# Two sums of a fused transformer block moved from GpSimd to VectorE, and its token operands, residual, weight loads and flag reordered

**Profile.** The page is one execution under the profiler, slowest core; times in us unless marked ns, Lnnn a source line. Parts: engine busy times, 40 slices in busy tenths (PEclk is TensorE's granted clock), DMA queues, the critical chain, the costliest instruction groups (busy, mean ns, idle before and its releaser), DMA issues.

```text
span 2524.7 us, 41233 instructions
## 1 busy us (share of the span) xinstructions
PE 2296.3 (91%) x15268; PEld 2106.4 (83%) x15268; DVE 1781.4 (71%) x3259; ACT 1470.5 (58%) x2705; POOL 1070.9 (42%) x1298
## 2 busy tenths in 40 slices
PE   8349999999999999999999999999999999999997
PEld 3338888889888888988898888889888888888887
DVE  5776777777777777777777777777777777777632
ACT  7335665555666565556655665665556566656544
POOL 1113544444444444444444444444444445444333
PEclk9578999999999999999999999999999999999998
DMA  7111111111111111101111110111111011111100
GB/s 235 43 33 57 34 38 46 46 46 29 38 34 38 46 46 46 41 27 39 33 46 46 46 45 22 46 31 41 46 46 46 25 43 33 38 46 38 38 22 9
DMA packets 93917, 110.36 MB, mean 44 GB/s; under 512 B 57872, under 2 KB 70288, under 8 KB 93712
## 3 DMA queue, kind: packets, MB, share of 16 engines
q1 hardware_dynamic: 90544, 96.13, 13.1%
q10 hardware_dynamic: 3168, 11.54, 1.5%
HBM read 95.05 MB, written 12.58 MB: 43 GB/s over the span
## 4 chain that ended last, share of the span: by engine, by line
PE 58%; DVE 13%; issue 11%; POOL 7%; DMA 6%; ACT 5%; DVEq 0%; POOLq 0%; ACTq 0%
PE bank L1471 32%; PE wide L1471 27%; DMA wcs<-w_cs 6%; POOL ha L595 4%; ACT L668 2%; DVE Vt L1138 1%; ACT gt L828 1%; DVE kk L1271 1%; DVE vw L1175 1%; DVE e L1213 1%; POOL kk L587 1%; DVE kk L1274 1%; DVE e L1220 1%; DVE x L1284 1%; DVE V L1134 1%
## 5 line engine op out<-in xcount | busy, mean ns | idle before, releaser
L595 POOL TENSOR_TENSOR ha<-gt,ha 128x256 fp32r<-128x256 f32 x512 | 433.5, 856 | 791.9 <-ACT gt L828 457.0
L1471 PE MATMUL wide<-ha,W_h 128*128 128x256 f32 x4096 | 546.5, 286 | 7.7 <-POOL ha L595 7.6
L1471 PE MATMUL wide<-hb,W_h 128*128 128x256 f32 x4096 | 546.2, 289 | 3.4 <-POOL hb L595 3.4
L1471 PEld LDWEIGHTS wide<-hb,W_h 128*128 128x128 f32 x4096 | 514.6, 190 | 12.5 <-POOL hb L595 4.1
L1471 PEld LDWEIGHTS wide<-ha,W_h 128*128 128x128 f32 x4096 | 508.8, 188 | 18.3 <-POOL ha L595 13.2
L668 ACT ACT_TABLE_LOAD x295 | 378.5, 1283 | 5.3
L1471 PE MATMUL bank<-hx,W 128*128 128x256 f32 x2048 | 320.3, 304 | 11.2 <-DVE gt L1306 8.7
L1471 PE MATMUL bank<-xn,wcs 128*128 128x256 f32 x1024 | 252.9, 390 | 70.6 <-DVE vw L1175 47.7
L1471 PEld LDWEIGHTS bank<-hx,W 128*128 128x128 f32 x2048 | 284.1, 202 | 24.6 <-DVE gt L1306 13.9
L1471 PEld LDWEIGHTS bank<-xn,wcs 128*128 128x128 f32 x1024 | 187.1, 192 | 111.8 <-DVE vw L1175 59.8
L828 ACT ACTIVATE gt<-wide,prm 128x256 f32<-128x256 f32 x512 | 246.4, 481 | 38.8 <-POOL hb L595 21.5
(11 more groups left out here) (233 smaller groups left out, 3414.4 us busy)
## 6 DMA issues: line engine op xcount, KB each, us to landing
wcs<-w_cs SPq DMA_DIRECT2D x128, 512.0 KB, 4.1
st<-h ACTq DMA_DIRECT2D x16, 512.0 KB, 4.5
cin<-c_in SPq DMA_DIRECT2D x64, 128.0 KB, 2.8
out<-hres SPq DMA_DIRECT2D x32, 256.0 KB, 4.4
tpq<-tg_later SPq DMA_DIRECT2D x4, 896.0 KB, 4.2
pq<-tpq SPq DMA_DIRECT2D x64, 52.0 KB, 2.4
st<-w ACTq DMA_DIRECT2D x6, 512.0 KB, 5.5
pq<-tpq SPq DMA_DIRECT2D x64, 32.0 KB, 2.2
```

The lines of the kernel that those rows point to most:

```text
L595: eng.tensor_tensor(split_to(u, 1), gt[:, u % 2], split_to(u, 0), ALU.subtract).then_inc(*c_pool.step(f"l{u}"))
L1471: return eng.matmul(out_, w, x, start=start, stop=stop, **kws)
```

**Timings so far.**

- measured, median of 3: 2523.51 us
- profiled execution, its own time: 2526.51 us
- its span: 2524.7 us
- TensorE matmuls busy: 2296.3 us, 91%
- VectorE busy: 1781.4 us, 71%
- ScalarE busy: 1470.5 us, 58%
- GpSimd busy: 1070.9 us, 42%
- mean granted TensorE clock: 0.967 of full speed
- `wcs<-w_cs` loads: 128 of 512 KB, 4.1 us to landing

**Reference program.**

```python
K = 2.0 * einsum('chn,hnl->chl', C_term, exp(log_dA[:, :, None] * arange(L))).real   # tokens h
# attention part: WKV recurrence, then channel mix
kvr = layernorm(x, g1, b1) @ W_tm; k, v, r = split(kvr, 3)
k = k*tmk + x_prev*(1-tmk); v = v*tmv + x_prev*(1-tmv); r = sigmoid(r*tmr + x_prev*(1-tmr))
y = wkv(time_decay, time_first, k, v)      # log-sum-exp recurrence over the tokens
x1 = x + r*y
xn = layernorm(x1, g2, b2)
kk = (xn @ W_cm)*cmk4 + xp4*(1-cmk4)       # 256 -> 1024
rr = sigmoid(xn*cmr + xp*(1-cmr))
attn = x1 + rr * (square(relu(kk)) @ W_cp) # 1024 -> 256
h = layernorm(x + attn)
# FFN: 256 -> 1024 (two), 1024 -> 1024 twice, 1024 -> 256
g = silu(tlin(h, w1, s1)) * tlin(h, w2, s2); g = gelu(tlin(g, h1)); g = gelu(tlin(g, h2))
out = layernorm(h + tlin(g, w3))
```

**Modification.**

- `d2 = k - m` of the WKV and `xx = x + x1` are made by VectorE (`wkv_max`, `b_xx`) and no longer by GpSimd.
- `g_v`, three VectorE operations for each half of the next chunk's token operands: the first half goes from between the k and v mixes to behind `wkv_bb`; the second half from behind `b_res` to behind `b_center3`.
- `b_res` goes ahead of the scan `aa`, and `wkv_aa` is split for it.
- A quarter of the channel-mix weights is loaded in two transfers, `W_cm` (`load_m`, released by the `cm` product two quarters earlier) and `W_cp` (`load_q`, released by the `cp` product).
- In step 1 the flag is gathered before `pass_part(3, 0)` and set before `pass_part(3, 2)`; TensorE's part of it goes ahead of `cm1`.

```diff
-        wcs = sb("wcs", [P, 2, 2, 2 * C])
+        wcs = sb("wcs", [P, 2, 2, 2, C])
...
-            def load_s(n, i):
+            def by_kind(i):
+                return w_cs[i].rearrange("p (m k x) -> p k m x", m=2, k=2)
+
+            def load_m(n, i):
+
+                if i >= 2:
+                    after(eng, b_pe, f"cm{i - 2}", n)
+                else:
+                    after(eng, b_pe, f"cm{i + 2}", n - 1)
+                eng.dma_start(wcs[:, i % 2, 0], by_kind(i)[:, 0]).then_inc(ld_m[i % 2], 16)
+
+            def load_q(n, i):
 
                 if i >= 2:
                     after(eng, b_pe, f"cp{i - 2}", n)
                 else:
                     after(eng, b_pe, f"cp{i + 2}", n - 1)
-                eng.dma_start(wcs[:, i % 2].rearrange("p m x -> p (m x)"), w_cs[i]).then_inc(ld_s[i % 2], 16)
+                eng.dma_start(wcs[:, i % 2, 1], by_kind(i)[:, 1]).then_inc(ld_q[i % 2], 16)
...
-            def a_d2(n, p):
-
-                after(eng, a_vec, "m", n)
-                eng.tensor_tensor(cur(e2[:, 0]), cur(kw[:]), cur(mw[:]), ALU.subtract).then_inc(*a_pool.step("d2"))
...
-            def b_xx(n, p):
-                after(eng, b_vec, "lo", n - 1)
-                if isinstance(n, int) and n == 0:
-                    eng.wait_ge(put_t[0], 32)
-                eng.tensor_tensor(win(x2[:]), cur(xw[:, p]), cur(x1w[:, p]), ALU.add).then_inc(*b_pool.step("xx"))
...
                     eng.scalar_tensor_tensor(cur(half(e1[:, 0], h)), prv(half(mw[:], h)), col("w", h), cur(half(mw[:], h)),
                                              ALU.add, ALU.subtract).then_inc(*a_vec.step(f"d1{h}"))
+                eng.tensor_tensor(cur(e2[:, 0]), cur(kw[:]), cur(mw[:]), ALU.subtract).then_inc(*a_vec.step("d2"))
                 eng.tensor_copy(e2[:, 0, :, 0], sw[:, :, NT]).then_inc(*a_vec.step("sc"))
...
+            def b_xx(n, p):
+                after(eng, a_vec, "x1s", n)
+                after(eng, b_vec, "lo", n - 1)
+                if isinstance(n, int) and n == CH - 1:
+                    after(eng, o_vec, "fix", 0)
+                eng.tensor_tensor(win(x2[:]), cur(xw[:, p]), cur(x1w[:, p]), ALU.add).then_inc(*b_vec.step("xx"))
...
                 if second:
+                    gather_flag()
                     pass_part(3, 0)
                 if B:
                     b_relu(n - 1, 0)
                 if A:
                     a_mix(n, 0)
-                if A and more(n):
-                    g_v(n + 1, 0)
                 if A:
                     a_mix(n, 1)
...
                 if B:
                     b_relu(n - 1, 1)
+                    b_xx(*b)
                 if A:
                     wkv_max(*a)
...
                 if second:
+                    set_flag()
                     pass_part(3, 2)
                 if A:
                     wkv_bb(*a)
+                if A and more(n):
+                    g_v(n + 1, 0)
                 if B:
                     b_relu(n - 1, 3)
...
                 if A:
+                    wkv_new(*a)
+                if B:
+                    b_res(*b)
+                if A:
                     wkv_aa(*a)
                 if first:
                     pass_part(2, 4)
-                if B:
-                    b_res(*b)
+                if A:
+                    wkv_gap(*a)
+                if B:
+                    b_center3(*b)
                 if A and more(n):
                     g_v(n + 1, 1)
-                if A:
-                    wkv_gap(*a)
-                if B:
-                    b_center3(*b)
...
                     pass_part(4, 4)
-                    set_flag()
```

More of the change, by code:

```diff
@@ L250, in build @@
         ld_0 = sem("ld_0")
-        ld_s = [sem("ld_s0"), sem("ld_s1")]
+        ld_m = [sem("ld_m0"), sem("ld_m1")]
+        ld_q = [sem("ld_q0"), sem("ld_q1")]
         ld_p = [sem(f"ld_p{i}") for i in range(RING)]
@@ L274, in build @@
         o_act = Line(sem("o_act"), ["x", "sq", "rstd", "sig"])
-        a_pool = Line(sem("a_pool"), ["sum", "sum_sq", "d2"])
+        a_pool = Line(sem("a_pool"), ["sum", "sum_sq"])
         a_pe = Line(sem("a_pe"), ["tok0", "tok1", "mean", "var", "kvr0", "kvr1", "kvr2"])
@@ L279, in build @@
         a_vec = Line(sem("a_vec"), ["xc", "nt", "nv", "ny", "xn", "xg0", "xg1", "k0", "k1", "v0", "v1", "r0", "r1",
-                                    "mc", "m", "d10", "d11", "sc", "s", "bb", "dl0", "dl1",
+                                    "mc", "m", "d10", "d11", "d2", "sc", "s", "bb", "dl0", "dl1",
                                     "mn", "mx", "ev", "ac", "aa", "n1", "n2", "y", "ry", "x1", "x1s"])
-        b_pool = Line(sem("b_pool"), ["sum", "sum_sq", "xx", "sum3", "sum_sq3"])
+        b_pool = Line(sem("b_pool"), ["sum", "sum_sq", "sum3", "sum_sq3"])
         b_pe = Line(sem("b_pe"), ["mean", "var", "cm0", "cm1", "cp0", "cm2", "cp1", "cm3", "cp2", "cp3",
@@ L286, in build @@
         b_vec = Line(sem("b_vec"), ["xc", "nt", "nv", "ny", "xn", "xg0", "xg1", "r0", "r1"]
-                     + [s for i in range(4) for s in (f"k{2*i}", f"k{2*i+1}", f"q{i}")]
+                     + [s for i in range(4) for s in (f"k{2*i}", f"k{2*i+1}", f"q{i}") + ("xx",) * (i == 1)]
                      + ["rv", "x2", "xc3", "nt3", "nv3", "ny3", "h", "hi", "lo"])
@@ L466, in stages @@
                 if has("B", n) and not (isinstance(n, int) and n == 1):
-                    load_s(n - 1, 0)
-                    load_s(n - 1, 1)
+                    load_m(n - 1, 0)
+                    load_m(n - 1, 1)
+                    load_q(n - 1, 0)
+                    load_q(n - 1, 1)
                 if isinstance(n, int) and n == 2 and lows:
@@ L471, in stages @@
                 if has("C", n) and lows:
-                    send_low(n - 2, c_pe.steps[:c_pe.steps.index("h21")])
+                    send_low(n - 2, c_pe.steps[:c_pe.steps.index("k7")])
                 if has("B", n):
-                    load_s(n - 1, 2)
+                    load_m(n - 1, 2)
+                if has("C", n) and lows:
+                    send_low(n - 2, ["k7"])
+                if has("B", n):
+                    load_m(n - 1, 3)
+                if has("C", n) and lows:
+                    send_low(n - 2, ["h20"])
+                if has("B", n):
+                    load_q(n - 1, 2)
                 if has("C", n) and lows:
@@ L477, in stages @@
                 if has("B", n):
-                    load_s(n - 1, 3)
+                    load_q(n - 1, 3)
                 if has("D", n):
@@ L490, in _ @@
             load_a(0)
-            load_s(0, 0)
-            load_s(0, 1)
+            load_m(0, 0)
+            load_m(0, 1)
+            load_q(0, 0)
+            load_q(0, 1)
             stages(0, 0)
@@ L648, in stages @@
                 lows(n, 8, 16)
-                if A:
-                    a_d2(*a)
-                if B:
-                    b_xx(*b)
                 lows(n, 16, 18)
@@ L728, in a_x @@
                 after(eng, a_pe, "tok1", n)
-                after(eng, b_pool, "xx", n - 2)
+                after(eng, b_vec, "xx", n - 2)
                 src = bank[S_A][:].rearrange("p (t c b) -> p c t b", c=CT, b=NB)
@@ L754, in a_exp @@
                 eng.activation(cur(e1[:, 0]), cur(e1[:, 0]), ACT.Exp).then_inc(*a_act.step("d1"))
-                after(eng, a_pool, "d2", n)
+                after(eng, a_vec, "d2", n)
                 eng.activation(cur(e2[:, 0]), cur(e2[:, 0]), ACT.Exp).then_inc(*a_act.step("d2"))
@@ L1209, in wkv_bb, with wkv_new @@
                 eng.tensor_scalar(cur(e1[:, 0]), cur(e1[:, 1]), 0.0, None, ALU.min).then_inc(*a_vec.step("mx"))
-            def wkv_aa(n, p):
+            def wkv_new(n, p):
                 after(eng, a_act, "ef2", n)
@@ L1214, in wkv_aa @@
                 eng.tensor_copy(e2[:, 0, :, 0], aw[:, :, NT]).then_inc(*a_vec.step("ac"))
+            def wkv_aa(n, p):
                 after(eng, a_vec, "ac", n)
@@ L1281, in b_res @@
                                          ALU.mult).then_inc(*b_vec.step("rv"))
-                after(eng, b_pool, "xx", n)
                 after(eng, b_vec, "rv", n)
@@ L1333, in d_out, with gather_flag @@
                                          ALU.mult).then_inc(*d_vec.step("o"))
-            def set_flag():
+            def gather_flag():
                 eng.wait_ge(w_nz, NPIECE)
@@ L1342, in set_flag @@
                                   ALU.not_equal).then_inc(w_nz, 1)
+            def set_flag():
                 eng.wait_ge(fl_sum, 1)
@@ L1442, in stages @@
                     pass_part(2, 4)
-                if B:
-                    b_res(*b)
-                if A and more(n):
-                    g_v(n + 1, 1)
                 if A:
@@ L1450, in stages @@
                     b_center3(*b)
+                if A and more(n):
+                    g_v(n + 1, 1)
                 if second:
@@ L1604, in b_cm @@
                     after(eng, b_vec, f"k{2 * i - 3}", n)
-                eng.wait_ge(ld_s[i % 2], 32 * n + 16 * (i // 2 + 1))
```

(12 more changed lines are left out.)

**Predicted.** TensorE was taken to set the pace at 73.15 us a step; removed waits of 47.7 + 22.8 + 10 + 31 x 0.8, 105 us, plus about 4 us (flag), less 10 us for new waits, gave 2425 us, between 2408 and 2452 us.

**After the run.** Run time went down by 3.2%.

The kernel takes 2443.57 us, the median of 4 runs (2438.96 to 2446.55), against 2525.36 us of the kernel before on the same chip: a ratio of 0.9676, 95% interval 0.9655 to 0.9697, so 82 us less. The profiled span went from 2524.7 to 2444.8 us.

The account below looks back on a forecast made before the run.

Parts of the forecast that it names:

- the last low parts: Last two FFN products' wait for GpSimd's low parts, about 1.3 us a step: most goes, 0.5 us of wait kept.
- Main cause, foreseen: Second channel-mix product's 1.62 us wait for the v mix, behind three token-operand operations: goes whole, 47.7 us in the sum.
- Weights: Fourth channel-mix product's 0.33 us wait for weights: goes as the load is released some 8 us earlier, 22.8 us in the run.
- New waits: Waits that appear newly after the change: an allowance of 10 us taken off the gain.
- The two operations moved to VectorE: VectorE takes two more operations of about 0.7 us each, but d1's pair shortens from 3.08 to about 0.9 us: counted even.
- the sum: TensorE's waits removed: 47.7 + 22.8 + 10 + 31 x 0.8, that is 105 us, and about 4 us from the flag.
- The flag: Third variance no longer stands behind the flag's 12.8 us wait: about 4 us gained, as VectorE's table work stays.
- The feared side: Halved loads with shorter rows land 5 us later than 4.1 us, cp2 and cp3 wait: about 2535 us; slower: chance 0.03.
- the 0.3 us before the third variance: Third layer norm's variance waits 0.32 us for GpSimd; the earlier residual and centring remove it.

**Why the prediction held, and which of its steps did not.**

The kernel went from 2525.36 to 2443.57 us. That lies in the predicted range of 2408 to 2452 us, 19 us above the point of 2425 us. One step of the prediction failed, that of the last low parts; three more were of the wrong size or had the wrong cause; and one effect was not in the sum and worked the other way. That the range held is in part luck.

- **Main cause, foreseen.** TensorE stood 1.62 us in each of 30 steps because VectorE made three token-operand operations between the k mix and the v mix. With these operations alone put back there the kernel took 2481.0 us, which gives back 37 us of the 82 us gained, and TensorE's wait for the v mix was 47.7 us again, to the tenth the value before the change.
- **Weights: wrong in cause, and near in size by luck.** I took 22.8 us for them, by the earlier release of the loads. The waits went, but not for that reason. With both halves of a load released as late as before, the kernel took 2446.64 us, within the interval of the changed kernel's 2443.57; only the 6.6 us of two waits in step 1 came back. It was the halving of the transfer: the 256 KB that the product needs landed in 3.0 us where the whole 512 KB took 4.0 us. And 7.2 of the 22.8 us stood in step 1, where TensorE now waits 7.1 us for the squared mix instead; only the other 15.6 us, and what each wait costs beyond its idle time, were gained.
- **The last low parts: the step that failed.** A low part is the rest that rounding leaves of an FFN operand, made by GpSimd. I took some 25 us off the waits of the last two FFN products for theirs, because residual and centring would come 1.3 us earlier against TensorE. They come earlier, but by 0.47 us (ScalarE's square stands 1.89 us behind the start of the third mean, and 2.36 us with the old order); the waits for low parts grew from 40.9 to 45.1 us, and with the old order put back the kernel took 2442.62 us, the same. The second half of the token operands had been moved onto the stretch in which GpSimd makes the low part that ScalarE needs before its table load; the gain at the square was lost there. What the stretch from the third mean to the seventh of the last layer's eight products did win, 10.43 against 10.94 us a step, it has with the old order too (10.44 us), and it stands where the third variance no longer waits. With these three operations of VectorE held until that low part was done, the kernel took 2411.34 us (0.9544 of the kernel before): the wait before the seventh product fell from 1.01 to 0.37 us, the eighth's was gone, and the granted clock stayed at 1.00 in the steady part.
- **New waits: too small.** I allowed 10 us. The last product with `W_cp` waits 0.54 us in nearly every step for the squared mix; with 7.1 us in step 1 these waits are 21.7 us. VectorE's square of the fourth mix took 1.26 instead of 0.69 us as GpSimd's low part started with it. Making that low part wait for the square took the kernel to 2427.85 us (0.9628 of the kernel before, against 0.9676, so 12 us less).
- **The two operations moved to VectorE** I counted as even. They cost 10 us: with both back on GpSimd the kernel took 2433.8 us. The price is not their 1.4 us on VectorE, since the kernel of 2427.85 us has them there too, but that the WKV got faster and drew the low part onto the square: it starts 2.83 us behind the fourth product with `W_cm`, and 4.26 us with the two operations on GpSimd.
- **Not in the sum:** a wait costs more than its idle time (1.78 us gained for 1.62 us of wait, 0.55 us for 0.33 us), and TensorE's busy time fell by 21.1 us. Added to 2443.57 us these would make some 2465 us (an estimate), outside the range; they offset most of the failed step.
- **The flag** was rightly small: the first product of the step behind the flag started 2.55 us earlier (194.62 against 197.17 us), 3.47 us if counted from the first product of the channel mix in the flag's own step; I had said 4 us.
- **The feared side** did not come: the halves land in 3.4 us (the median of the run), the whole took 4.1 us, in spite of shorter rows, so the 2535 us that a landing 5 us later would have given stayed away.

What stays open: what decides whether the clock falls behind the same two waits (21 of 29 steps). The parts were undone one at a time, and their prices do not add up to 82 us, as some stand in for each other (the place of the operands, the wait for the square). That the 0.3 us before the third variance went in every variant I put down to GpSimd's low parts having left VectorE's scan and second operand half, by the traces alone.

**What to carry to other kernels.**

Order an engine's list by which consumer stands on the path: fill-in work goes behind the operation that the bottleneck waits for, even if its own input is ready first. When VectorE and GpSimd both read SBUF, look at which of their operations start together before moving one; a wait added to one of them can be a gain, here 12 us on GpSimd and 33 us on VectorE. When one wait of TensorE's is taken out, look which later wait takes its place, as in step 1 here. An earlier start in a chain is worth only what its next in-order neighbour lets through.

**What the runs showed of the hardware.**

VectorE and GpSimd lengthened each other: VectorE's square of 0.69 us took 1.26 us when a GpSimd low part started 0.01 us ahead of it, and the two low parts made there took 1.85 us, against 1.45 us where they started behind the square, in the kernel with the two sums on GpSimd. A pair of WKV operations on VectorE took 3.08 us beside GpSimd's two sums and 0.88 us without them. The Trainium skill, page "SBUF — State Buffer", section "Who interferes with whom", says that a VectorE instruction with two SBUF inputs contends with a GpSimd instruction that reads SBUF, and that issue order decides who waits; the two that started at 1233.84 and 1233.85 us agree with the first, and with the low part made to start behind the square the square took 0.69 us again and the kernel 12 us less.

TensorE's granted clock went to 0.50, its lower level of 1.2 GHz, for about 3 us behind two waits of 1.01 and 0.40 us, and cost up to 0.59 us. It did so in 21 of 29 steady steps with these same two waits, and in 8 of 29 in the kernel with the first half of the operands put back; behind a single wait of 0.37 us at the same place it stayed at 1.00, the level of 2.4 GHz, in all 29. The Trainium skill, page "TensorE: Matmul & The Clock Gate", section "What's actually happening", says that the clock has only the full and the half rate and follows how busy the engine has recently been; the stretches at 0.50 and 1.00 agree with the two rates, and what beyond these waits the clock followed, the runs do not separate. I had not expected that waits this short, with TensorE 93% busy over the run, still bring it down.
